# Half-precision idle matmuls beside the pivots and in the trips of a QR elimination, eight-core transformer block

### Which function is being tuned?

```python
U, _ = jnp.linalg.qr(P)                      # P: 288 x 64
R = expm(A)                                  # A: skew 64 x 64, from silu(cond) @ W.T + b
z = jnp.einsum('btn,nd->btd', x, U)
x = x + jnp.einsum('btd,nd->btn', jnp.einsum('btd,bde->bte', z, R) - z, U)
mod = jax.nn.swish(c) @ w_mod + b_mod        # shifts, scales and gates, 6 x 288
...
xn = _ln(x) * (1 + sc_msa[:, None, :]) + sh_msa[:, None, :]
qkv = xn @ w_qkv + b_qkv                     # 16 heads of 18
q, k = _ln(q, g_q), _ln(k, g_k)
o = softmax(q @ k.T * HD ** -0.5) @ v        # per head
x = x + g_msa[:, None, :] * (o @ w_proj + b_proj)
xn2 = _ln(x) * (1 + sc_mlp[:, None, :]) + sh_mlp[:, None, :]
x = x + g_mlp[:, None, :] * (_gelu(xn2 @ w1 + b1) @ w2 + b2)
```

### What was edited?

Matmuls whose result nothing reads are put into PE's stream during the elimination. Each multiplies 64 columns of the half-precision identity with a moving operand of 4 x 128 columns and writes to a bank of PSUM that later work overwrites. `keep_warm_beside` places bursts of them beside the pivots: the burst `(k, n)` waits until the sign of pivot `k` is made and then issues `n` matmuls. `keep_warm` places some without a wait: 1 behind `turn_rows`, 2 behind `turn_factors`, 1 behind `move_roots`, and 4 behind `update_next`, in the steps from 1 on. The table `CHAIN_IDLE`, all zeros, goes.

```diff
-CHAIN_IDLE = ((0, 0),) * STEPS
+WARM_OLD = {1: ((2, 3), (3, 3)), 2: ((0, 2), (1, 2), (2, 2))}
+WARM_ROWS = {1: ((4, 3), (5, 3), (6, 3)), 3: ((5, 3), (6, 3)), 4: ((6, 2),), 5: ((6, 2),), 6: ((6, 2),)}
+WARM_NEXT, WARM_TRIP = 4, (1, 2, 1)
...
+        idle_out = ps[D:P128, 5, :].rearrange("p (c k) -> p c k", k=P128)
...
+            def keep_warm(n):
+
+                for _ in range(n):
+                    pe.matmul(idle_out, ident16[:, D:P128], ident16[:, :].unsqueeze(1).broadcast_to([P128, 4, P128]), start=True, stop=True,
+                              skip_group_check=True)
+
+            def keep_warm_beside(u, bursts):
+
+                for k, n in bursts:
+                    pe.wait_ge(sgn_ok, signed(u) + k + 1)
+                    keep_warm(n)
...
             for u in range(STEPS):
                 if 0 < u < BLOCKS:
                     update_rest(u - 1)
-                keep_clock(CHAIN_IDLE[u][0], 5)
                 ahead_of_old(u)
+                if u == 1:
+                    pe.wait_ge(const_ready, 2)
+                keep_warm_beside(u, WARM_OLD.get(u, ()))
                 if u < BLOCKS:
                     replicate_old(u + 1)
-                keep_clock(CHAIN_IDLE[u][1], 5)
                 behind_old(u)
+                keep_warm_beside(u, WARM_ROWS.get(u, ()))
                 if u < BLOCKS:
                     turn_rows(u)
+                    if u > 0:
+                        keep_warm(WARM_TRIP[0])
                     turn_factors(u)
+                    if u > 0:
+                        keep_warm(WARM_TRIP[1])
                     move_roots(u)
+                    if u > 0:
+                        keep_warm(WARM_TRIP[2])
                     replicate_change(u)
                     if u < BLOCKS - 1:
                         update_next(u)
+                        if u > 0:
+                            keep_warm(WARM_NEXT)
```

### What does the profiler show before the change?

One profiled execution on the slowest core, in us unless ns is written; L12 is line 12 of the kernel. 1 busy time (PEld: TensorE's weight loads), 2 busy tenths in 40 slices (PEclk: granted clock), 3 DMA queues, 4 the chain that ended last, 5 costly groups with the idle time before them and its releaser, 6 DMA issues.

```text
span 233.5 us, 4305 instructions; the slowest of 8 cores (230.7 to 233.5 us)
## 1 busy us (share of the span) xinstructions
PE 184.9 (79%) x1457; PEld 111.3 (48%) x1457; DVE 136.0 (58%) x557; ACT 122.0 (52%) x272; POOL 70.8 (30%) x166
## 2 busy tenths in 40 slices
PE   1685329788995957967867899978979999968990
PEld 1443128336524515526534577645333433768870
DVE  0769875666603806916605618999887531786811
ACT  3422482392355673493353874584768889205400
POOL 5755711025015006333101043034635454060000
PEclk9999999755555575575575999999999999999887
DMA  2999999869920003234200028000000000000001
GB/s 27 236 283 220 220 225 253 169 154 224 262 58 0 0 0 41 26 33 54 19 0 0 3 25 88 4 0 0 3 0 3 3 3 6 0 3 1 0 29 30
DMA packets 8706, 15.80 MB, mean 68 GB/s; under 512 B 2046, under 2 KB 6183, under 8 KB 8392
## 3 DMA queue, kind: packets, MB, share of 16 engines
q1 hardware_dynamic: 7176, 12.75, 21.5%
q0 software_dynamic: 1504, 2.73, 10.3%
HBM read 12.43 MB, written 0.29 MB: 54 GB/s over the span
## 4 chain that ended last, share of the span: by engine, by line
PE 52%; DVE 20%; ACT 14%; issue 7%; POOL 2%; DMA 1%; SPq 1%; POOLq 0%; ACTq 0%; DVEq 0%
PE ps L1279 6%; PE ps L1535 4%; PE ps L1679 3%; PE ps L1324 3%; PE ps L1671 3%; DVE blk L1763 3%; PE ps L1206 2%; PE ps L1257 2%; PE ps L1299 2%; PE ps L1521 2%; ACT a_prob L1033 2%; DVE blk L1735 2%; PE ps L1191 2%; PE ps L1115 2%; DVE rcp L1745 2%
## 5 line engine op out<-in xcount | busy, mean ns | idle before, releaser
L1033 ACT ACTIVATE a_prob<-ps 128x1024 f32<-128x1024 f32 x32 | 31.4, 1027 | 10.1 <-PE ps L1521 10.1
L1776 DVE TENSOR_TENSOR r_own<-blk,inv_root 64x72 f32<-64x72 f32 x8 | 1.8, 227 | 33.1 <-ACT inv_root L690 33.0
L1535 PE MATMUL ps<-a_prob,a_x 128*32 128x256 f32 x256 | 20.2, 391 | 1.0 <-ACT a_prob L1033 1.0
L710 ACT ACTIVATE a<-ps 128x288 f32<-128x288 f32 (+7 forms) x28 | 10.5, 395 | 20.0 <-PE ps L1282 9.8
L1279 PE MATMUL ps<-a_wh,a_x 128*128 128x288 f16 x72 | 17.5, 335 | 0.9 <-ACT a L710 0.9
L1763 DVE SCALAR_TENSOR_TENSOR blk<-prod,rcp,blk 128x72 f32<-128x72 f32 (+20 forms) x63 | 16.6, 264 | 2.2
L1735 DVE SCALAR_TENSOR_TENSOR blk<-blk,sgn,r_kept 128x9 f32<-128x9 f32 (+14 forms) x63 | 14.6, 232 | 5.3 <-ACT blk L684 3.3
L1521 PE MATMUL ps<-a_wh,a_prob 64*128 64x256 f16 x128 | 13.7, 273 | 0.8 <-DVE a_prob L1994 0.6
L1115 PE MATMUL ps<-r_own,ident_wide 64*64 64x72 f32 x16 | 3.8, 338 | 11.9 <-DVE r_own L1776 11.9
L1754 DVE TENSOR_TENSOR prod<-blk 128x72 f32<-128x72 f32 (+20 forms) x63 | 13.2, 209 | 0.0
L1745 DVE RECIPROCAL rcp<-blk 128x1 f32<-128x1 f32 (+1 forms) x71 | 11.5, 162 | 2.4
(11 more groups left out here) (356 smaller groups left out, 493.7 us busy)
## 6 DMA issues: line engine op xcount, KB each, us to landing
a_prob<-in_W_fold SPq DMA_DIRECT2D x1, 2304.0 KB, 20.1
a_mod<-in_w_mod SPq DMA_DIRECT2D x1, 1296.0 KB, 26.7
a_prob<-in_w SPq DMA_DIRECT2D x1, 1296.0 KB, 19.0
a_x<-in_x_own SPq DMA_DIRECT2D x1, 1152.0 KB, 33.5
a_mod<-in_w SPq DMA_DIRECT2D x1, 1152.0 KB, 9.3
a_x<-in_x_t SPq DMA_DIRECT2D x1, 1024.0 KB, 9.6
a_w<-in_w_qkv SPq DMA_DIRECT2D x1, 864.0 KB
a_mod<-in_w_mod SPq DMA_DIRECT2D x1, 648.0 KB, 6.5
```

Of the source, the lines that this page charges most:

```text
L710: act.activation(to, src, ACT.Copy, scale=scale).then_inc(signal, 1)
L1033: act.activation(prob[:, n % SLOTS, :], ps[:, slot:slot + 2, :].rearrange("p a q -> p (a q)"), ACT.Exp, scale=HD ** -0.5).then_inc(exp_don ...
L1535: mm = pe.matmul(ps[32 * h:32 * h + 32, 4 + u // 2, OWN * (u % 2):OWN * (u % 2) + OWN], v_op[:, t, HG * u + h, :], prob[:, n % SLOTS, at:a ...
```

### How long did it take before?

| what | value |
|---|---|
| time, median of 3 runs | 234.71 us (234.27 to 234.85) |
| the profiled execution's own time | 235.25 us |
| its span, slowest core (core 4) | 233.5 us |
| spans of the eight cores | 230.7 to 233.5 us |
| mean granted TensorE clock of the cores | 0.823 to 0.857 |
| PE busy | 184.9 us (79%) |
| DVE busy | 136.0 us (58%) |
| ACT busy | 122.0 us (52%) |
| POOL busy | 70.8 us (30%) |
| the chain that ended last | PE 52%, DVE 20%, ACT 14%, issue 7% |

### Faster or slower?

Slower: a run takes 0.74% more time than it did.

The changed kernel took 237.23 us (median of 20 runs, 235.15 to 241.57), the kernel before 234.88 us (20 runs, 234.08 to 235.82). The ratio is 1.0074, with a 95% interval of 1.0052 to 1.0095. The ratios in this text leave out executions in a slower state of the chip, so that they are not exactly the quotients of the medians. The forecast was 227 us.

A forecast was written before the change was run, and what follows sets the result against it. The prediction took PE at its lower clock to bound the elimination from 54 us on; 12 us gained from the clock less 4.4 us for idle matmuls gave 7.6 us less, 227 us, range 218 to 238 us.

The forecast's parts named there:

- What the idles cost: Idle matmuls in the elimination: 0.4 us in each of seven trips, 0.4 us behind a trip four times, together 4.4 us.
- the bursts beside the pivots lie in idle time: Bursts beside the pivots in the elimination: they fill time in which PE is idle, so no cost was counted.
- the elimination is bound by PE at the lower clock: Elimination from the step at 54 us on: PE bounds the chain at clock 0.50 to 0.66; full clock would save 20.2 us.
- How much of the clock comes back: Five stretches of the elimination: the clock falls again at times, so 60% of the 20.2 us is gained, 12 us.
- The early clock: Early elimination: the clock falls near 44 us, behind a stretch with PE mostly idle, which the bursts fill.
- The way to the other side: Elimination: clock stays at half, each trip costs about 1 us, the four behind it 1.3 us more; near 244 us.

### Why was the prediction wrong?

**The main cause, outright.** Idle matmuls raise the clock, but those in and behind the trips (a trip is the exchange of small matmuls and copies between two steps of the elimination) stand in PE's program order between links of the chain, and the idle matmuls of the change cost there a little more than the clock gives back. With those in and behind the trips left out and the bursts beside the pivots kept, the kernel took 234.07 us, ratio 1.0012 (0.9977 to 1.0048) to the kernel before: the loss goes away with them. With every idle matmul made of one row instead of 128, so that it takes the same slots and does not lift the clock, the kernel took 247.58 us, 5.6% above the kernel before; with 128 rows it took 237.23 us, 0.7% above. So all the slots together cost 13.9 us (247.58 less the 233.72 us of the kernel before on that chip) at the clock of the kernel before, and the higher clock returns 4.9%, about 11 us, a part of which is only that the idles themselves run faster.

**What the idles cost: the term that failed most.** It was put at 4.4 us: 0.4 us for each of seven trips, 0.4 us for each of four places behind a trip, nothing for the bursts. In the changed kernel the chain that ended last holds 10.5 us of idle matmuls on the mean core, an upper bound of their cost: 5.0 us inside the trips, 3.0 us behind them, 2.5 us of bursts. At the higher clock a trip of step 1 is 2.64 us with them and 1.80 us without, 0.84 us more and not 0.4; there are no gaps to fill in it, since on core 0 before the matmuls from `turn_factors` on follow one another without a break (they start at 28.32, 28.84 and 29.27 us and last 0.59, 0.50 and 0.48 us). At the lower clock, which the forecast left out of this term although it expected it in 40% of the time, the four inside lasted 1.85 us (core 4 with one-row idles) and the four behind 1.84 us (core 0 of the changed kernel). With the bursts gone and the clock low in the first trips, a trip of step 1 took 3.99 us and the kernel 243.18 us, 3.8% more than before.

**That the bursts beside the pivots lie in idle time: right alone, not in the changed kernel.** Alone they cost nothing that can be measured, and they make the first trip run at the higher clock (1.80 us against 2.43 us). In the changed kernel those of step 3 held up the trip: on core 0 six of them, 2.58 us at the lower level, stood between PE's other work and `turn_rows`, which began at 51.2 us, 1.8 us after the row that it waits for was ready. In the kernel before it began at once.

**That the elimination is bound by PE at the lower clock: half right.** From the step at 54 us on, PE's work beside the pivots is on the chain. But other limits are close behind, and the forecast named only the pivots of DVE among them. In step 4 PE came 1.0 us earlier to the matmul that needs DVE's mask and waited 1.16 us for it, since the trip had brought DVE the pivots no earlier. At the end of a step the roots wait in ACT's own list of copies, 7.8 us long in step 6 on core 0 in either kernel. And a load can end last: with bursts and the four behind each trip, it was on the chain of six cores, for 5.9 to 13.5 us. The forecast took busy time times (1 - clock) over whole stretches, 20.2 us, and took 40% off for a clock that falls again, nothing for these limits.

**How much of the clock comes back: mis-sized, and in the wrong place.** The forecast took 60% of the 20.2 us, 12 us. In steps 4 to 7 (from one copy of the moved roots to the next, 71.7 us in all) the lower level was granted for 61.4 us before and 42.7 us after (medians over the cores, added up over the steps), so 30% of it went, not 60%. Half of these 18.7 us, 9.4 us, would be the gain if PE were the bound in all of it. The four steps together took 71.7 us before and 71.4 us after, and the chain holds 4.3 us of idle matmuls in them, so at most some 4.6 us came back there (an estimate from these numbers). On core 0 the higher level was granted from 71.5 to 74.9, 85.1 to 88.5 and 98.8 to 109.0 us, which is where PE waits for ACT and where the trips are, filled with idles; from 58 to 70, 75 to 85 and 89 to 98 us, where PE works through the thin float32 matmuls and is the bound, it was 0.50, as it was before in all but the last one or two microseconds of each. The cores differ: core 4, with 30.7 us at the lower level in these steps, ended the elimination 2.3 us earlier than before, and core 2, with 47.8 us, 6.5 us later.

**The early clock: wrong reading.** The forecast said that the clock falls near 44 us after a stretch in which PE was idle. On core 0 it had not been high before: the moved roots' matmuls took 0.50 us at 28.8 us, their time at the lower level, and 0.34 us at 42.0 us. The first rise on record is at 39.2 to 41.9 us on the eight cores, and the clock fell again 3.4 to 6.8 us later. The change moved that first rise to 23.7 to 26.9 us, and the time at the higher level up to the end of the elimination from 24 to 62 us on average over the cores.

**The way to the other side** was named (clock stays at half, 244 us). Its own terms, seven trips of 1 us and four places of 1.3 us, add up to 12.2 us, so 247 us and not 244, and the kernel with one-row idles is just that case: 247.58 us. The measured time lies between the two and inside the range of 218 to 238 us, but that is luck and not a working of the forecast: the range was wide enough for a gain and for a loss, and the chance given to slower, 0.18, was too small for two terms of 12 and 4.4 us that were both guesses.

**Which idles do the harm.** Beside the bursts, the four inside each trip alone give a ratio of 1.0130 (1.0036 to 1.0225), the four behind each trip alone 1.0103 (1.0018 to 1.0188), both 1.0074 (1.0052 to 1.0095). They cannot be told apart, and do not add up. Confined to steps 4 to 7, the four inside give 1.0013 (0.9971 to 1.0055), which points to a cost of steps 1 to 3: with them in every trip steps 2 and 3 took 13.04 and 12.71 us, without them there 11.72 and 11.39 us. The four behind each trip shortened steps 2 and 3 by 1.0 and 1.1 us against bursts alone and cost behind the trips 4 to 6, where PE is the bound: the chain of the mean core holds 1.8 us of them in each of steps 5 to 7, and step 5 took 17.13 us with them and 15.75 us with bursts alone. That step 4 took 20.24 us and not 19.40 us is not theirs, as none of them is on the chain in it; the load is, on six cores.

**The metric is the slowest core.** With bursts and the four inside the trips the mean span of the cores was 232.1 us and the slowest core 3.2 us above it, where the kernel before has 230.5 and 1.7 us on the same chip; with bursts and the four behind the trips 232.1 and 3.1 us against 230.7 and 2.0 us. So in both about half of the loss is a longer mean, and half that the cores differ more.

**What stays open.** Why both groups together cost no more than one is not shown. That the higher clock which one group brings makes the other cheaper fits the 62 us at the higher level with both, against 56 and 52 us with either, but was not tried in a way that holds the clock fixed. Nor was the change tried without the bursts of step 3 alone. Nor was it tried whether 128-row idles inside the thin stretch from 58 to 70 us would hold the clock there.

The Trainium skill's page "TensorE: Matmul & The Clock Gate", under Terms, puts the penalty at the throttled time times one minus the granted share. The measured step times fall short of it here: 18.7 us less at the lower level in steps 4 to 7 would be 9.4 us, and the steps became 0.3 us shorter with 4.3 us of idle matmuls on their chain; a part of that time another engine ended last. The same page says in Part 1 that "the default state is throttled, and activity releases the throttle"; the trace of the kernel before agrees, with 0.50 us at 28.8 us for the matmuls that take 0.34 us at 42.0 us.

### What carries over to other kernels?

Work that only keeps the clock up must stand where PE waits for something that is certain to come later, as behind a wait on a pivot; between the links of a dependency chain it is paid in full, and at the lower clock twice. Even behind such a wait it costs when the engine is late there with its other work, as in step 3 here. Before counting a higher clock as gain, ask stretch by stretch what ends last when PE is faster (the mask of DVE, the copies of ACT, a load), and run the filler once in a form that takes the same time and lifts nothing: it gives the cost alone.

### What did the runs show of the hardware?

- The granted clock column shows 1.00 ahead of its first record. On core 0 before, these two groups stand in stretches that both read 1.00 (start, length, line), and only the second is at the higher level:

```profile
28.84 0.50 PE L1115 MATMUL ps<-r_own,ident_wide 64*64 64x72 f32 x2
...
42.04 0.34 PE L1115 MATMUL ps<-r_own,ident_wide 64*64 64x72 f32 x2
```

- The same can happen to a whole core. In the kernel with one-row idles core 3 has a mean granted clock of 0.940 and is the slowest of all, 247.5 us; its moved roots take the lower level's 0.50 us in a stretch that reads 1.00:

```profile
core 3: 247.5 us, clock 0.940
```

```profile
83.58 0.50 PE L1118 MATMUL ps<-r_own,ident_wide 64*64 64x72 f32 x2
```

- Equal time on PE is not equal for the clock. With 128 rows the first rise of the clock came at 23.7 to 26.9 us, with one row, in the same places and as long at the same level, at 41.8 to 43.3 us on the seven cores with a good record, much as without any idles (39.2 to 41.9 us).
- Each core gets its own pattern of the two levels, and the metric takes the slowest of eight. Beside the two kernels told above, with bursts alone the mean span of the cores fell from 230.5 to 229.9 us on the same chip, but the slowest core lay 2.6 us above the mean where it lay 1.7 us above it before, and the time stayed.
